# A graph network on one core: the product of node scalars and their norm factor moved from VectorE to GpSimd, ahead of GpSimd's addition

### What is the reference?

```python
h = jnp.maximum(_layernorm(x, axis=-1), 0.0)
x = x + _L0_gnn_ref(h, ...)          # which begins, for each node, with
    s, v = node[:, :CS], node[:, CS:].reshape(n, CV, 3)
    s_n, v_n = _equiv_layernorm(s, v, gamma_s, beta_s, gamma_v)
    ...                              # s_n: by rsqrt of the variance; v_n: by 1/rms
    out = node + ...                 # node is h
```

### Which lines change?

GpSimd now does the product of scalars and factor, as soon as the factors are ready and ahead of its addition of the same step; VectorE does it no more. The addition's wait for the product falls away, since both are on one engine. Before VectorE overwrites a set of factors two steps on, it now also waits for the product that read the set.

```diff
                 def step(k, at, i):
+                    if inside(k, 1, S + 1):
+                        hold(r_ready, k + 2)
+                        if inside(k, 3, S + 1):
+                            hold(g_out[(at - 1) % GB], 16 * uses(at - 3, i, GB))
+                        nc.gpsimd.tensor_tensor(g[:, (at - 1) % GB, :, 0:C0], h[:, (at - 1) % HB, :, 0:C0],
+                                                r[:, at % 2, 1].unsqueeze(2).to_broadcast([P, NG, C0]), ALU.mult).then_inc(gs_ready, 1)
                     if inside(k, 0, S):
                         hold(h_ready, NG * (k + 1))
-                        if inside(k, 1, S):
-                            hold(gs_ready, k)
                         nc.gpsimd.tensor_tensor(x[:, at % XB], x[:, at % XB], h[:, at % HB], ALU.add).then_inc(x1_ready, 1)
...
                     if inside(k, 3, S + 1):
                         dve.wait_ge(gv_ready, k - 2)
+                        dve.wait_ge(gs_ready, k - 2)
...
                     factors(t, k, at, pieces)
-                    if inside(k, 1, S + 1):
-                        dve.wait_ge(r_ready, k + 2)
-                        if inside(k, 3, S + 1):
-                            dve.wait_ge(g_out[(at - 1) % GB], 16 * uses(at - 3, i, GB))
-                        v.tensor_tensor(g[:, (at - 1) % GB, :, 0:C0], h[:, (at - 1) % HB, :, 0:C0],
-                                        r[:, at % 2, 1].unsqueeze(2).to_broadcast([P, NG, C0]), ALU.mult).then_inc(gs_ready, 1)
                     straight(pieces)
```

### Where does the old version spend its time?

The page is one execution under the profiler, slowest core; times in us unless marked ns, Lnnn a source line. Parts: engine busy times, 40 slices in busy tenths (PEclk is TensorE's granted clock), DMA queues, the critical chain, the costliest instruction groups (busy, mean ns, idle before and its releaser), DMA issues. The chain is left out here.

```text
span 3368.4 us, 77921 instructions
## 1 busy us (share of the span) xinstructions
PE 2468.4 (73%) x16926; PEld 2167.2 (64%) x16926; DVE 2986.7 (89%) x15269; ACT 2202.5 (65%) x6676; POOL 1534.0 (46%) x1308
## 2 busy tenths in 40 slices
PE   1000699999999588874777777776476479999998
PEld 0000599999998577754666666665366457777776
DVE  7999799999999888867999999998888678888885
ACT  3888577777777344444666666665244378888885
POOL 1444555555553488874455544452377501111111
PEclk9999999999999799997999999998688889999999
DMA  4887433332331255541111111110255466666663
GB/s 175 323 320 299 140 94 94 94 95 86 95 94 60 38 70 68 69 59 50 48 51 51 51 49 48 50 51 26 100 165 162 123 182 148 160 146 160 146 144 52
DMA packets 156526, 373.64 MB, mean 111 GB/s; under 512 B 42298, under 2 KB 85338, under 8 KB 145552
## 3 DMA queue, kind: packets, MB, share of 16 engines
q1 hardware_dynamic: 66640, 249.49, 21.5%
q0 software_dynamic: 89664, 121.73, 19.6%
HBM read 210.91 MB, written 167.15 MB: 112 GB/s over the span
## 5 line engine op out<-in xcount | busy, mean ns | idle before, releaser
L939 PE MATMUL e_tp<-weights_all,e_normed 128*128 128x128 f32 x1176 | 202.6, 283 | 566.8 <-DMA e_normed<-table_g,dst 345.1
L939 PEld LDWEIGHTS e_tp<-weights_all,e_normed 128*128 128x128 f32 x1176 | 145.2, 150 | 607.6 <-issue 537.4
L992 ACT COPY e_turned<-e_tp 128x384 f32<-128x384 f32 x980 | 468.4, 478 | 75.9 <-PE e_tp L939 54.8
L1532 POOL DMA_INDIRECT out<-a_rows,row x196 | 310.5, 1584 | 131.9 <-ACT a_rows L1608 106.6
L1781 POOL DMA_DIRECT2D out<-f_o x98 | 83.5, 852 | 598.8 <-DVE f_o L1836 590.1
L912 POOL DMA_INDIRECT e_rows<-out,src x196 | 199.2, 1016 | 333.7 <-ACT weights_l L1031 149.1
L1608 ACT COPY a_rows<-a_out 128x160 f32<-128x160 f32 x394 | 115.7, 294 | 342.3 <-DMA out<-a_rows,row 185.9
L912 POOL DMA_INDIRECT e_normed<-table_g,src x196 | 201.7, 1029 | 245.9 <-PE e_tp L939 221.9
L1564 PE MATMUL a_out<-weights_l,a_turned 128*128 128x160 f32 x788 | 205.8, 345 | 133.5 <-ACT a_turned L1603 131.1
L1535 POOL DMA_INDIRECT table_agg<-a_rows,row x196 | 197.1, 1006 | 166.0 <-ACT a_rows L1608 119.6
L1564 PEld LDWEIGHTS a_out<-weights_l,a_turned 128*128 128x128 f32 x788 | 128.4, 204 | 191.1 <-ACT a_turned L1603 180.7
(11 more groups left out here) (319 smaller groups left out, 9901.7 us busy)
## 6 DMA issues: line engine op xcount, KB each, us to landing
n_x<-in_x SPq DMA_DIRECT2D x28, 1120.0 KB, 7.4
out<-n_x SPq DMA_DIRECT2D x28, 1120.0 KB, 4.1
table_g<-n_g SPq DMA_DIRECT2D x28, 1120.0 KB, 4.9
table_agg<-e_fill SPq DMA_DIRECT2D x49, 640.0 KB
q_x<-out SPq DMA_DIRECT2D x49, 640.0 KB
f_x<-out SPq DMA_DIRECT2D x49, 640.0 KB, 3.9
f_agg<-table_agg SPq DMA_DIRECT2D x49, 640.0 KB, 5.7
out<-f_o POOLq DMA_DIRECT2D x98, 320.0 KB
```

What stands on the lines that cost most here:

```text
L939: last = nc.tensor.transpose(tp[:, slot, c * P:(c + 1) * P], src[:, c * P:(c + 1) * P], w["ident"])
L992: nc.scalar.copy(turned[:, KINDS.index(kind), j % RING], tp[:, slot, 0:3 * P]).then_inc(tp_moved, 1)
L1532: dma = nc.gpsimd.indirect_dma_start(table, to, rows[:, i % EG], None, bounds_check=bound, oob_is_err=False, compute_op=ALU.add)
```

### How fast was the old version?

| | |
|---|---|
| time, median of 3 runs | 3371.01 us (3369.76 to 3374.76) |
| profiled execution | 3370.5 us, its span 3368.4 us |
| node stage in the trace | about 29 to 355 us |
| VectorE busy from 100 to 200 us | 99.34 us |
| ScalarE busy from 100 to 200 us | 90.35 us |
| GpSimd busy from 100 to 200 us | 46.50 us |
| DMA share and rate from 100 to 200 us | 0.85, 324 GB/s |

### Faster or slower?

Change in run time: +0.31%.

The changed kernel took 3382.78 us (median of 6 runs, 3379.51 to 3385.19), the kernel before 3371.49 us beside it (6 runs, 3369.76 to 3375.1). The ratio is 1.0031, with a 95% interval from 1.0018 to 1.0044: 11.3 us slower, clear of the scatter and about half of what was forecast (21 us).

What follows compares the result with a forecast made beforehand. VectorE was taken to bound the node stage, standing until GpSimd's later addition ends: about 0.7 us over 27 steps (19 us), 1 us at the stage's end, with a dearer product 21 us in all, so 3392 us, between 3380 and 3409.

Steps and rivals of the forecast that it cites:

- The bound of the step: Node stage: VectorE sets the pace at 10.65 us a step; relieved of 1.09 us, the floor would be ScalarE's 9.68 us.
- That chain and addition exclude each other: Node stage: VectorE's factor operations do not run beside GpSimd's addition; one of about 0.2 us took 4.77 us.
- The rival, that this was an exception of the first step: Node stage: chain runs beside the addition after the first step; step 9.68 us, 26 us less, 3345 us; faster: chance 0.06.
- The size: Node stage: each step grows by about 0.7 us to 11.4 us, 21 us in all, giving 3392 us.
- when the addition begins: GpSimd, each node-stage step: the addition begins near 183.45 instead of 182.48, after the product and two handovers.
- The product was costed at the addition's rate: GpSimd's product, node stage: 896 columns cost 1.97 us, at the addition's 4.92 us for 2240 columns.
- A handover of 0.15 us between product and addition: GpSimd, node stage: the second of two handovers of some 0.15 us, before the addition begins.
- The first handover: Node stage, from ready factors to GpSimd's product: one of two handovers of some 0.15 us.
- all 27 steps grow: Node stage: growth of about 0.7 us in each of 27 steps, 19 us together.
- a product dearer than the addition's rate: GpSimd's product, node stage: somewhat dearer than its rate, bringing the total slowdown to 21 us.
- The 1 us for the end of the stage: End of the node stage: 1 us more, besides the 19 us over 27 steps.
- A rival, that the later result of the addition costs: Rival from a follow-up, GpSimd's order turned round: addition ends 5.2 us after factors, step about 9.6 us, 3346 us; no chance given.

### Why was the prediction right about the direction and forecast nearly twice the slowdown?

**Main cause.** The kernel became slower because VectorE's factor chain cannot begin while GpSimd's addition runs, and GpSimd's product, put ahead of the addition, moved the addition's end back. The chain's first operation, on 42 columns, went from 0.23 to 1.72 us in every step of the mid stage and ended 0.08 us after the addition, and the step grew from 10.65 to 11.02 us. In 25 of the stage's steps that makes 9.2 us, and the end of the stage grew by 1.2 us: 10.4 us, where the whole kernel became 11.3 us slower. With half of the addition left out and the product still on GpSimd, that operation fell back to 0.23 us, the step to 9.53 us and the time to 3338.6 us. With one more product on GpSimd in the kernel before, of which nothing else made use, the step went to 12.15 us and the time to 3412.2 us.

This agrees with the Trainium skill: "SBUF — State Buffer", section "Who interferes with whom", says that "A DVE instruction with two SBUF inputs contends with a GpSimd instruction that reads SBUF", and that one with at most one input in SBUF does not, outside certain modes. Here the chain's operations with two inputs stood (the first of them reads two parts of the statistics tile), and the statistics, with one input, took 3.25 us for 14 rows beside the addition as in the kernel before. The runs show that these operations stand until GpSimd's instruction ends; what in the chip holds them, they do not show.

**The bound of the step: right, and 0.15 us too high.** The prediction took VectorE as the engine that sets the pace, with ScalarE's 9.68 us as the floor once VectorE is relieved. With half of the addition left out the step fell to 9.53 us, and ScalarE was busy for 100.00 of 100 us. The floor came out lower because 9.68 us adds two rows whose ends overlap. VectorE's own work, 5.22 us to the chain and 0.23 + 4.08 us for it, makes the same 9.53 us, so both engines were full there, and the rows do not tell which of them sets the pace. The relief was real, 1.1 us a step, and all of it was lost to standing.

**That chain and addition exclude each other: right.** It was read from one operation of the first step that took 4.77 us and ended with the addition. The rival, that this was an exception of the first step and the time would fall to 3345 us, did not come about. The trace of the kernel before spoke against it already: in the last two steps with an addition the chain's first operation took 3.1 us instead of 0.23 us and ended with the addition.

**The size: too high.** The prediction had the step at about 11.4 us and the time at 3392 us; measured were 11.02 and 3382.8 us, near the lower end of its range. The term that failed is when the addition begins, counted from the end of the factor chain: put at 2.28 us, it was 1.93 us. The product was costed at the addition's rate, 1.97 us, and took 1.69 us. A handover of 0.15 us between product and addition was added, but the addition began 1.65 us after the product had begun, with no gap at all. From product's to addition's start that is 1.65 us instead of 2.12 us, 0.47 us too much. The first handover was put 0.12 us too low, 0.16 us where 0.28 us passed. The rest, 0.35 us a step, is 8.8 us over the 25 steps that grew. The forecast also let all 27 steps grow (two did not, 1.4 us) and added 1 us for a product dearer than the addition's rate, where it was cheaper. Together that is 11.2 us, about the 10.6 us between the 21 us forecast and the 10.4 us by which the stage grew. The 1 us for the end of the stage was about right (1.2 us), and the chain kept its length, as assumed: 4.08 us from the end of its first operation to the end of its last in both kernels.

**A rival, that the later result of the addition costs: no.** With the order on GpSimd turned round, the addition first and the product behind it, x + h was ready 1.7 us earlier, and the kernel took 3382.4 us, as with the product first.

### What carries over to other kernels?

Before work is moved from VectorE to GpSimd, look at which of VectorE's operations then fall into GpSimd's busy time: small operations with two inputs may stand until GpSimd's instruction ends, as here (1.72 us for 0.23 us), and the profile shows them as long busy rows, not as waits. An engine with more than half of its time free can still be the wrong place; what counts is the gap between the end of its work and the moment at which VectorE needs to go on, which was 0.1 us here before the change. Cost each moved operation by a row of its own kind where a trace has one, and give no handover between two instructions of one engine that wait for nothing new.

### What did the runs show of the hardware that was not expected?

- GpSimd's cost is not one rate. The addition of two full tiles took 4.92 us for 2240 columns and 2.56 us for 1120, so 2.11 ns a column and about 0.2 us fixed; by that, an estimate, the product of 896 columns would take 2.09 us, and with its second input one number per 64 columns it took 1.69 us. Whether the multiplication or this input makes it cheaper, no run shows.
- Between two GpSimd instructions that follow without a gap, VectorE got in one operation and no more: with the addition ahead of the product, in the two steps without row statistics, the chain's first operation stood for 3.24 us until the addition ended, and the second for 1.73 us until the product ended.
- With the step at 9.53 us the stage moved 363 GB/s at a DMA share of 0.98 (from 100 to 200 us), where the kernel before had 324 GB/s at 0.85, and ScalarE was still busy for all of that stretch.
